# First feed-forward layer on split float16 operands, in a layer of two feed-forwards around an attention

## The chip, the core and the metric

The kernel runs on one core of a Trainium2 chip. The core has a matrix engine (PE, TensorE; its weight loads are listed apart as PEld), a vector engine (DVE, VectorE), a scalar engine (ACT, ScalarE), a general engine (POOL, GpSimd) and queues for data movement (SP). Each engine runs its own list of instructions in order, and engines wait for each other by semaphores. The matrix engine writes to PSUM, and ACT or DVE carry what lies there into SBUF. The metric is the device time of one execution in microseconds (us).

## What is computed

The input x has 2 sequences of 2048 rows with 256 channels. The reference adds half a feed-forward of the normalised rows, an attention of the normalised rows, and half a second feed-forward with the same weights:

```python
def _ffn(x, ...):
    gf = _global_net(x.mean(axis=1, keepdims=True), ...)
    out = x
    for _ in range(3):
        tf = _coupling_net(out, ...)          # 256 -> 256 -> 128 -> 64 -> 1, gelu between, sigmoid behind
        combined = 0.7 * gf + 0.3 * tf
        coupling = 0.1 + adaptive_range * (combined - 0.5) * 2.0
        out = out + coupling * _twist(out)    # four quarters swapped, two negated
    return out
x = x + 0.5 * _ffn(_layernorm(x), ...)
x = x + _attn(_layernorm(x), ...)
x = x + 0.5 * _ffn(_layernorm(x), ...)
```

The first layer is linear in `out`, and a twist applied twice is the negative of what it started from. So the kernel multiplies by the first-layer weights `w1` only once per tile: `y` is the state times `w1`, `z` the twisted state times `w1`, and each cycle replaces y by y + c z and z by z - c y with the coupling c of every row.

## The kernel before

The program has three blocks one after the other: the first feed-forward (about 0 to 176 us of the trace, into whose end the projections of the attention reach), the attention (to about 934 us), and the second feed-forward (to the end). Both feed-forwards come from one function, `ffn` (L140).

A feed-forward works on 8 tiles of 512 rows; four tiles are one sequence. A tile goes through these steps:

- **Normalise** (`normalise`, L617, DVE): four blocks of 128 rows, with mean and variance from earlier statistics.
- **Turn** (`turn_normed`, L325, PE): the rows are transposed in float32 into one PSUM area, `ps_turn`, in two pairs of blocks. A pair may be overwritten by the next tile only when it has been copied.
- **Copy** (`keep_normed`, L445, ACT): four operations bring the turned tile into `xn_ch` in float32, one half with the sign of the twist, and add up the sum of each channel. These sums give the mean (`mean_of`, L628 and L630, DVE) that the small global net needs (`global_layer`, L337 to L343, PE).
- **Units** (`unit`, L347 to L358, PE): unit (tile, 0) is y, unit (tile, 1) is z. A unit has 2 halves of output channels, each of 2 float32 products of 128x512 (`w1`, and `w1_neg` for the negated half); the trace shows each float32 product as two passes, so a unit is 8 passes of L358. ACT copies a half at a time (`keep_unit`, L476).
- **Three cycles**, which are jobs (tile, cycle), 24 in all, in the list `order` (L156). A job is: gelu of y (L489, ACT), second layer (L396, PE), gelu (L555), third layer (L386, PE), gelu (L541), gate product (L373 and L377, PE), the two tanh (L499 and L501, ACT). If a further cycle follows, DVE makes the new y and z (`rotate`, L652 to L671). Behind the last cycle the rows' new values follow from four factors per row (`last_coupling`, L709 to L720, `shift`, L512 on ACT, `finish`, L735).

Nothing schedules by itself: PE runs a loop over steps n = 0 to 26. In step n it does the gate product of job n-3, the third layer of job n-2, the global net if it stands there, the second layer of job n-1, then the units of `units_at[n]` and the turning of tiles of `norm_at[n]`. Two units stand ahead of step 0, two in each of steps 0 and 1, one each in steps 2 and 3, and one in each of steps 8 to 15, tiles 4 to 7. Tile 4 is turned in step 2, tiles 5 and 6 in step 3, tile 7 in step 4. ACT and DVE run lists made in the same way; `rotate(n - 3)` stands in DVE's step n. So rotations 0 to 3, of the first cycle of tiles 0 to 3, stand in steps 3 to 6, and the mean of the second sequence in step 6 ahead of rotation 3.

In the second feed-forward tiles 0 and 1 are normalised before its block begins, by the attention block, which also made its `w1_neg` and its statistics (`next_moments`, behind a wait on `rows_counted`). The attention also uses the memory of `xn_ch`, as two float16 areas.

## Time and profile before

| | us |
|---|---|
| median of 3 runs | 1112.15 (1108.09 to 1114.36) |
| the profiled execution | 1110.22 |
| its span | 1108.0 |
| PE busy | 1020.2 |
| DVE busy | 737.6 |
| ACT busy | 663.2 |

Span is the time between the first and the last instruction of the profiled execution; 2.2 us of its time lie around it. Busy times are of the whole span, so they mix the three blocks. The granted clock of PE is given as a share of its full 2.4 GHz: 1.00 is that level, 0.50 is 1.2 GHz; the mean over the span is 0.979. In the views, `x8` counts instructions that stand in one row, and "idle before" in square brackets is the time for which the engine stood still ahead of a row, with what ended it.

### The profile page before, as it was taken

The numbers are of one execution on the slowest core, as the hardware profiler recorded it, in microseconds if no ns is written. First come the engines' busy times: TensorE is split into PE (matmuls) and PEld (weight loads), VectorE is DVE, ScalarE is ACT, GpSimd is POOL, SyncE is SP. The second block draws the span as 40 slices with busy tenths as digits, with TensorE's granted clock in tenths as the row PEclk, the third lists the DMA queues.
The fourth block names the chain that finished last, engine by engine and source line by source line (L and its number), as shares of the span: only waits on it lengthen the run. The fifth ranks groups of instructions, "written<-read, shape, count | busy, mean of one in ns | idle before, by whom it ended". The sixth has DMA issues, their size and how long they took to land. (4 is left out here: it accounts for less than half of the span.)

```text
span 1108.0 us, 41906 instructions
## 1 busy us (share of the span) xinstructions
PE 1020.2 (92%) x18127; PEld 678.5 (61%) x18127; DVE 737.6 (67%) x1705; ACT 663.2 (60%) x1321; POOL 178.2 (16%) x212
## 2 busy tenths in 40 slices
PE   5999989899889999999999999999999998999983
PEld 3454445444357777777777677777777775454441
DVE  6287798996447566665756566675666665087587
ACT  3786787765354645545455555546455454686787
POOL 2400001233321121212112121211212110000000
PEclk9999989999979999999999999999999999999997
DMA  7000000455621111112111111211111100000012
GB/s 236 1 1 1 1 1 18 183 192 208 208 51 27 43 37 34 45 28 50 30 42 38 32 46 28 51 27 43 37 35 44 28 4 2 0 1 2 19 58 77
DMA packets 86646, 55.62 MB, mean 50 GB/s; under 512 B 54336, under 2 KB 78912, under 8 KB 85312
## 3 DMA queue, kind: packets, MB, share of 16 engines
q1 hardware_dynamic: 85936, 52.68, 15.8%
q8 instruction: 144, 2.36, 0.9%
q14 instruction: 38, 0.31, 0.1%
q10 hardware_dynamic: 528, 0.26, 0.1%
HBM read 27.50 MB, written 25.17 MB: 48 GB/s over the span
## 5 line engine op out<-in xcount | busy, mean ns | idle before, releaser
L2089 DVE TENSOR_TENSOR feats<-pair,gmask 128x1024 f32<-128x1024 f32 x120 | 147.0, 1225 | 128.9 <-PE pair L1728 128.9
L1969 ACT ACTIVATE probs<-pair 128x1024 f32<-128x1024 f32 x120 | 121.7, 1015 | 134.5 <-PE pair L1809 134.5
L2069 DVE TENSOR_REDUCE neg_max<-pair 128x4 bf16<-128x640 f32 (+1 forms) x128 | 103.5, 809 | 48.6 <-PE pair L1680 38.3
L396 PE MATMUL ffn_ps<-ffn_act,packed 128*128 128x512 f32 x192 | 97.0, 628 | 0.0
L1556 POOL TENSOR_TENSOR qf_low<-qf,qf_high 128x512 f16<-128x512 f32 x32 | 37.3, 1167 | 369.5 <-ACT qf_high L1954 369.5
L358 PE MATMUL ffn_ps<-xn_ch,packed 128*128 128x512 f32 x192 | 92.1, 603 | 0.0
L1728 PE MATMUL pair<-qf_high,kf_high 32*128 32x128 f16 x992 | 90.3, 215 | 1.6 <-DVE v_ext L2040 0.8
L1728 PE MATMUL pair<-qf_low,kf_high 32*128 32x128 f16 x992 | 90.0, 215 | 0.0
L1728 PE MATMUL pair<-qf_high,kf_low 32*128 32x128 f16 x992 | 90.0, 215 | 0.0
L1755 PE MATMUL ps_local<-probs,v_ext 128*32 128x128 f32 x1984 | 68.7, 279 | 9.5 <-ACT probs L1969 7.7
L1755 PE MATMUL ps_global<-feats,v_ext 128*32 128x128 f32 x1984 | 74.4, 279 | 0.4 <-issue 0.2
L1809 PE MATMUL pair<-q_high,k_mix 32*128 32x128 f16 x992 | 69.3, 215 | 0.0
L1809 PE MATMUL pair<-q_low,k_mix 32*128 32x128 f16 x992 | 69.3, 215 | 0.0
L1074 POOL TENSOR_TENSOR qk_split<-ffn_yz,qk_split 128x1024 f16<-128x1024 f32 x16 | 34.2, 2141 | 209.3 <-ACT qk_split L1256 209.3
L476 ACT ACTIVATE ffn_yz<-ffn_ps 128x512 f32<-128x512 f32 x64 | 37.8, 597 | 45.8 <-PE ffn_ps L358 45.5
L1755 PEld LDWEIGHTS ps_local<-probs,v_ext 128*32 128x32 f32 x1984 | 50.9, 111 | 21.3 <-ACT probs L1969 13.1
L358 PEld LDWEIGHTS ffn_ps<-xn_ch,packed 128*128 128x128 f32 x192 | 36.7, 194 | 44.2 <-issue 44.2
L1755 PEld LDWEIGHTS ps_global<-feats,v_ext 128*32 128x32 f32 x1984 | 51.7, 110 | 14.0 <-DVE feats L2089 7.7
L1946 ACT ACTIVATE qf<-pair 128x512 f32<-128x512 f32 x32 | 19.1, 597 | 68.4 <-PE pair L1636 68.4
L489 ACT ACTIVATE ffn_act<-ffn_y_next,packed 128x512 f32<-128x512 f32 x64 | 46.4, 726 | 19.6 <-DVE ffn_y_next L671 10.3
L396 PEld LDWEIGHTS ffn_ps<-ffn_act,packed 128*128 128x128 f32 x192 | 33.0, 192 | 38.6 <-issue 31.6
L1544 POOL TENSOR_TENSOR kf_low<-kf,kf_high 128x512 f16<-128x512 f32 x32 | 36.9, 1154 | 119.7 <-ACT kf_high L1934 119.7
(268 smaller groups left out, 2473.2 us busy)
## 6 DMA issues: line engine op xcount, KB each, us to landing
log_blk<-log_k SPq DMA_DIRECT2D x31, 256.0 KB, 3.0
x_tok<-L_attn_x_dram SPq DMA_DIRECT2D x8, 512.0 KB, 8.2
k_strips<-qk_split SPq DMA_DIRECT2D x32, 128.0 KB, 2.3
q_strips_high<-qk_split SPq DMA_DIRECT2D x32, 128.0 KB, 2.3
q_strips_low<-qk_split SPq DMA_DIRECT2D x32, 128.0 KB, 2.3
log_k<-ffn_yz SPq DMA_DIRECT2D x4, 1024.0 KB, 4.2
log_k<-ffn_y_next SPq DMA_DIRECT2D x4, 1024.0 KB, 4.2
k_mix<-k_strips SPq DMA_DIRECT2D x32, 128.0 KB, 2.7
```

Source lines behind the costliest of these rows:

```text
L358: m = nc.tensor.matmul(ps1[:, m_ch, :], w[:, m_ch * P:(m_ch + 1) * P], state(h, tile), start=(i == 0), stop=(i == 1))
L396: nc.tensor.matmul(ps2[:, :], w2[:, k, :], act1[:, k, :], start=(k == 0), stop=(k == MCH - 1)).then_inc(l2_done, 1)
L476: nc.scalar.activation(yz[:, slot(tile), which, m_ch, :], ps1[:, m_ch, :], ACT.Copy)\
L489: nc.scalar.activation(act1[:, m_ch, :], src, ACT.Gelu, bias=b1[:, m_ch:m_ch + 1]).then_inc(gelu1_done, 1)
L1544: nc.gpsimd.tensor_tensor(kf_low[:, n % RING, :, :], kf32[:, :, :], kf_high[:, n % RING, :, :], ALU.subtract).then_inc(kf_low_ready, 1)
L1556: nc.gpsimd.tensor_tensor(qf_low[:, n % 2, :, :], qf32[:, n % 2, :, :], qf_high[:, n % 2, :, :], ALU.subtract).then_inc(qf_low_ready, 1)
L1728: m = nc.tensor.matmul(dst[:, bank, (2 * gi + side) * P:(2 * gi + side + 1) * P], kf[strip(r), at, group, :], qf[strip(r), n % 2, group, : ...
L1755: m = nc.tensor.matmul(bank[strip(r), g * P:(g + 1) * P], v_ext[:, at, g * PER_G + r, :], weights[:, 2 * half + r // ROWS, head, side, :], ...
L1809: m = nc.tensor.matmul(dst[:, bank, (2 * gi + side) * P:(2 * gi + side + 1) * P], k_mix[strip(r), group, at, :], q[strip(r), n % 3, group, :],
L1969: nc.scalar.activation(probs[:, g, :, :, :].rearrange("p h s q -> p (h s q)"), src.rearrange("p h s q -> p (h s q)"), ACT.Exp)\
L2069: nc.vector.tensor_reduce(neg_max[:, ROWS * rows:ROWS * (rows + 1), GS * half:GS * (half + 1)], pairs[Q_PAIR[g]][:, :, :].rearrange("p b ( ...
L2089: m = nc.vector.tensor_tensor(feats[:, g, :, :, :].rearrange("p h s q -> p h (s q)"), src.rearrange("p h s q -> p h (s q)"), flat(gmask[:, ...
```

## The change

The float32 array `xn_ch` becomes `x_parts`, two float16 arrays of the same bytes: `x_high`, what ACT copies from PSUM, now rounded to float16, and `x_low`, the rest, PSUM minus `x_high`. The rest is made by a new function of DVE, `low_normed`: four operations of 128x256 per tile, two per pair of blocks, each pair behind ACT's copies of it. Since it reads `ps_turn`, turning the next tile waits for `low_normed` of the tile before (`xn_low_kept`) and no longer for ACT's copy (`xn_kept`).

The weights `w1`, multiplied by 64, are split the same way once, in `split_weights` (three operations, with waits between, in place of `negate_weights`), into `w1_parts`: three weight matrices (two halves and the negated one) with a high and a low part each. Both feed-forwards use them, so the attention no longer makes a negated copy. Its `next_moments` waits on `ctx_ready` in place of `rows_counted`, which is gone.

A unit has, per half of output channels, six float16 products: for each of the two terms high times high, high rows times low weights, and low rows times high weights. The last two are those on `x_low`, and wait for it. ACT's copy of a unit divides by 64.

`low_normed` stands in DVE's list by hand: in the first feed-forward, tiles 0 to 2 each behind the normalising of the next tile and tile 3 ahead of the mean; in the second, tiles 0 and 1 behind the normalising of tiles 2 and 3, tiles 2 and 3 ahead of the mean; in both, by the table `lows_at`, tile 4 ahead of rotation 0, tiles 5 and 6 behind it, tile 7 ahead of rotation 2.

```diff
+        x_parts = sb("x_parts", [P, HALVES, 2 * NBLK * P], F16)
+        x_high, x_low = x_parts[:, :, 0:NBLK * P], x_parts[:, :, NBLK * P:2 * NBLK * P]
+
+        W1_SCALE = 64.0
+        w1_parts = sb("w1_parts", [P, 3, 2, D1], F16)
...
+            lows_at = {3: ((4,), (5, 6)), 5: ((7,), ())}
...
-                                    pe.wait_ge(xn_kept, 4 * (tile - 1) + 2 * pair + 2)
+                                    pe.wait_ge(xn_low_kept, 4 * (tile - 1) + 2 * pair + 2)
...
-                            terms = ([(w1[:, 0, :], 0), (w1[:, 1, :], 1)] if which == 0
-                                     else [(w1[:, 0, :], 1), (w1_neg[:, :], 0)])
+                            terms = ((0, 0), (1, 1)) if which == 0 else ((0, 1), (2, 0))
+                            passes = [(w, 0, h, part) for w, h in terms for part in (0, 1)] + [(w, 1, h, 0) for w, h in terms]
...
-                                for i, (w, h) in enumerate(terms):
-                                    m = nc.tensor.matmul(ps1[:, m_ch, :], w[:, m_ch * P:(m_ch + 1) * P],
-                                                         state(h, tile), start=(i == 0), stop=(i == 1))
+                                for i, (w, x_part, h, w_part) in enumerate(passes):
+                                    if i == 4 and m_ch == 0:
+                                        pe.wait_ge(xn_low_kept, 4 * (tile + 1))
+                                    m = nc.tensor.matmul(ps1[:, m_ch, :], w1_parts[:, w, w_part, m_ch * P:(m_ch + 1) * P],
+                                                         state(x_part, h, tile), start=(i == 0), stop=(i == 5))
...
-                                        xn_ch[:, h, blk * P:(blk + 2) * P].rearrange("p (j c) -> p j c", j=2),
+                                        x_high[:, h, blk * P:(blk + 2) * P].rearrange("p (j c) -> p j c", j=2),
...
-                                nc.scalar.activation(yz[:, slot(tile), which, m_ch, :], ps1[:, m_ch, :], ACT.Copy)\
+                                nc.scalar.activation(yz[:, slot(tile), which, m_ch, :], ps1[:, m_ch, :], ACT.Copy,
+                                                     scale=1.0 / W1_SCALE)\
...
-                        def negate_weights():
-                            nc.vector.tensor_scalar(w1_neg[:, :], w1[:, 1, :], -1.0, None, ALU.mult).then_inc(w_ready, 1)
+                        def split_weights():
+                            high = mark(nc.vector.tensor_scalar(w1_parts[:, 0:2, 0, :], w1, W1_SCALE, None, ALU.mult))
+                            dve.wait_ge(inner, high)
+                            low = mark(nc.vector.scalar_tensor_tensor(w1_parts[:, 0:2, 1, :], w1, W1_SCALE, w1_parts[:, 0:2, 0, :],
+                                                                      ALU.mult, ALU.subtract))
+                            dve.wait_ge(inner, low)
+                            nc.vector.tensor_scalar(w1_parts[:, 2, :, :], w1_parts[:, 1, :, :], -1.0, None, ALU.mult)\
+                                .then_inc(w_ready, 1)
+
+                        def low_normed(tile):
+                            for pair in range(2):
+                                blk = tile * BLK_T + 2 * pair
+                                dve.wait_ge(xn_kept, 4 * tile + 2 * pair + 2)
+                                for h, scale in ((0, ones_col), (1, twist_sign)):
+                                    at = (slice(None), h, slice(blk * P, (blk + 2) * P))
+                                    nc.vector.scalar_tensor_tensor(
+                                        x_low[at].rearrange("p (j c) -> p j c", j=2), ps_turn[:, pair, :, h * P:(h + 1) * P],
+                                        scale[:, 0:1], x_high[at].rearrange("p (j c) -> p j c", j=2), ALU.mult, ALU.subtract)\
+                                        .then_inc(xn_low_kept, 1)
                         def mean_of(b):
                             dve.wait_ge(xn_kept, 4 * TILES_B * (b + 1))
...
-                            negate_weights()
+                            split_weights()
                             statistics_of(*parts[2])
                             deviations(1)
                             normalise(1)
+                            low_normed(0)
                             statistics_of(*parts[3])
                             deviations(2)
                             normalise(2)
+                            low_normed(1)
                             deviations(3)
                             normalise(3)
+                            low_normed(2)
                             low, high = parts[4]
                             statistics_of(low, low + 2 * BLK_T)
+                            low_normed(3)
                             mean_of(0)
                             statistics_of(low + 2 * BLK_T, high)
                         else:
                             for tile in range(STARTED, TILES_B):
                                 normalise(tile)
+                                low_normed(tile - STARTED)
                             statistics_of(*parts[1])
+                            for tile in range(TILES_B - STARTED, TILES_B):
+                                low_normed(tile)
                             mean_of(0)
...
+                            for tile in lows_at.get(n, ((), ()))[0]:
+                                low_normed(tile)
                             if 3 <= n < JOBS + 3 and order[n - 3][1] < CYCLES - 1:
                                 rotate(n - 3)
+                            for tile in lows_at.get(n, ((), ()))[1]:
+                                low_normed(tile)
...
-                                    dve.wait_ge(rows_counted, BLK_B)
+
+                                    dve.wait_ge(ctx_ready, BLK_B + 1)
                                     for blk in range(BLK_B):
                                         a = nc.vector.bn_aggr(start["moments"][:, blk, :], stats[:, blk, :])
                                     a.then_inc(next_counted, 1)
-                                    nc.vector.tensor_scalar(start["w1_neg"][:, :], w1[:, 1, :], -1.0, None, ALU.mult)
```

The order of instructions shows three places; line numbers are those of each kernel. First, DVE at the start of the first feed-forward, where `w_neg` was made. Before:

```order
L130 TENSOR_SCALAR gain<-packed 128x1
L622 TENSOR_SCALAR ffn_w_neg<-packed 128x256
L599 BN_STATS stats<-x_tok 128x6 x4
L602 BN_AGGR ffn_moments<-stats 128x2 x4
L607 RECIPROCAL ffn_rstd<-ffn_std 128x4
L617 TENSOR_SCALAR ffn_y_next<-x_tok,ffn_moments,ffn_rstd 128x256 x4
L599 BN_STATS stats<-x_tok 128x6 x4
```

Now:

```order
L135 TENSOR_SCALAR gain<-packed 128x1
L631 TENSOR_SCALAR w_parts<-packed 128x2x256
L633 SCALAR_TENSOR_TENSOR w_parts<-packed,w_parts 128x2x256
L636 TENSOR_SCALAR w_parts<-w_parts 128x512
L608 BN_STATS stats<-x_tok 128x6 x4
L611 BN_AGGR ffn_moments<-stats 128x2 x4
L616 RECIPROCAL ffn_rstd<-ffn_std 128x4
L626 TENSOR_SCALAR ffn_y_next<-x_tok,ffn_moments,ffn_rstd 128x256 x4
L645 SCALAR_TENSOR_TENSOR x_parts<-ffn_ps_turn,ones_col,x_parts 128x256
L645 SCALAR_TENSOR_TENSOR x_parts<-ffn_ps_turn,twist_sign,x_parts 128x256
...
L608 BN_STATS stats<-x_tok 128x6 x4
```

Three operations on the weights stand where one stood, ahead of the statistics and the normalising of tile 1 (`ffn_y_next`), and behind that normalising the low part of tile 0 (`x_parts` from `ps_turn`, four rows of which two are shown).

Second, DVE around rotation 0 (its five rows begin with `ffn_c_now`), in both feed-forwards. Before:

```order
L617 TENSOR_SCALAR ffn_y_next<-x_tok,ffn_moments,ffn_rstd 128x256 x12
L652 TENSOR_SCALAR ffn_c_now<-ffn_gate,gain,ffn_base 128x512
L656 TENSOR_TENSOR ffn_c_times<-ffn_yz,ffn_c_now 128x1024
L663 TENSOR_TENSOR ffn_y_next<-ffn_yz,ffn_c_times 128x1024
L666 TENSOR_TENSOR ffn_c_times<-ffn_yz,ffn_c_now 128x1024
L668 TENSOR_TENSOR ffn_yz<-ffn_yz,ffn_c_times 128x1024
L617 TENSOR_SCALAR ffn_y_next<-x_tok,ffn_moments,ffn_rstd 128x256 x4
L652 TENSOR_SCALAR ffn_c_now<-ffn_gate,gain,ffn_base 128x512
```

Now, with four rows of low parts for each tile, cut:

```order
L626 TENSOR_SCALAR ffn_y_next<-x_tok,ffn_moments,ffn_rstd 128x256 x12
L645 SCALAR_TENSOR_TENSOR x_parts<-ffn_ps_turn,ones_col,x_parts 128x256
L645 SCALAR_TENSOR_TENSOR x_parts<-ffn_ps_turn,twist_sign,x_parts 128x256
...
L678 TENSOR_SCALAR ffn_c_now<-ffn_gate,gain,ffn_base 128x512
L682 TENSOR_TENSOR ffn_c_times<-ffn_yz,ffn_c_now 128x1024
...
L694 TENSOR_TENSOR ffn_yz<-ffn_yz,ffn_c_times 128x1024
L645 SCALAR_TENSOR_TENSOR x_parts<-ffn_ps_turn,ones_col,x_parts 128x256
L645 SCALAR_TENSOR_TENSOR x_parts<-ffn_ps_turn,twist_sign,x_parts 128x256
...
L626 TENSOR_SCALAR ffn_y_next<-x_tok,ffn_moments,ffn_rstd 128x256 x4
L678 TENSOR_SCALAR ffn_c_now<-ffn_gate,gain,ffn_base 128x512
```

Between the normalising of tiles 4 to 6 and rotation 0 stands the low part of tile 4, and between rotation 0 and the normalising of tile 7 stand those of tiles 5 and 6, eight operations in all.

Third, PE in step 3: third and second layer, unit (3, 1), the turning of tiles 5 and 6. Before:

```order
L386 MATMUL ffn_ps<-ffn_act,packed 64x256 x2
L396 MATMUL ffn_ps<-ffn_act,packed 128x512 x2
L358 MATMUL ffn_ps<-xn_ch,packed 128x512
L358 MATMUL ffn_ps<-xn_ch,ffn_w_neg 128x512
...
L325 MATMUL ffn_ps_turn<-ident,ffn_y_next 128x128 x16
L373 MATMUL ffn_ps<-ffn_act,w_rep 128x256 x2
```

Now:

```order
L394 MATMUL ffn_ps<-ffn_act,packed 64x256 x2
L404 MATMUL ffn_ps<-ffn_act,packed 128x512 x2
L366 MATMUL ffn_ps<-x_parts,w_parts 128x512 x12
L331 MATMUL ffn_ps_turn<-ident,ffn_y_next 128x128 x16
L381 MATMUL ffn_ps<-ffn_act,w_rep 128x256 x2
```

Four float32 products have become twelve float16 ones; the turning of tiles 5 and 6 stands where it stood, but the second of them is now behind the low part of tile 5, which stands behind rotation 0 on DVE.

## Rows read from the trace of the kernel before

**Rows 1.** The page, busy time: us, share of the span, instructions.

```profile
PE 1020.2 (92%) x18127; PEld 678.5 (61%) x18127; DVE 737.6 (67%) x1705; ACT 663.2 (60%) x1321; POOL 178.2 (16%) x212
```

**Rows 2.** The page, costliest groups: line, engine, operands, count | busy, mean ns | idle before.

```profile
L358 PE MATMUL ffn_ps<-xn_ch,packed 128*128 128x512 f32 x192 | 92.1, 603 | 0.0
```

**Rows 3.** The chain of waits, second feed-forward: start us, us, what.

```profile
949.16 6.97 PE ffn_ps L358 x16
...
971.52 1.09 PE ffn_ps_turn L325 x8
...
1002.99 3.43 PE ffn_ps L358 x8
...
1034.44 0.58 PE ffn_ps L386 x4
...
1047.81 0.58 PE ffn_ps L386 x4
```

**Rows 4.** Timeline of PE, attention projections: start us, us, line, operands [idle before].

```profile
184.60 0.38 PE L1167 MATMUL ffn_ps<-xn_ch,w_q_high 128*128 128x512 f16 x1
...
186.97 0.38 PE L1167 MATMUL ffn_ps<-xn_ch,w_q_high 128*128 128x512 f16 x1
```

**Rows 5.** Single lines of DVE: duration ns min/median/max, first and last start, forms.

```profile
L1310 DVE TENSOR_TENSOR xn_ch<-ffn_ps_turn,xn_ch x16: 677/680/690, 178.6 to 271.7; 128x512 f16<-128x512 f32 x16
...
L2040 DVE SCALAR_TENSOR_TENSOR v_ext<-pair,attn_kept x32: 411/414/415, 302.5 to 892.3; 128x256 f32<-128x256 f32 x32
...
L1129 DVE SCALAR_TENSOR_TENSOR w_q_low<-stage_rows,w_q_high x1: 683/683/683, 82.7 to 82.7; 128x512 f16<-128x512 f32 x1
...
L617 DVE TENSOR_SCALAR ffn_y_next<-x_tok,ffn_moments,ffn_rstd x56: 403/407/414, 9.7 to 981.5; 128x256 f32<-128x256 f32 x56
```

**Rows 6.** Timeline of DVE in the second feed-forward, normalising (L617) and rotations (from L652).

```profile
970.08 4.02 DVE L617 TENSOR_SCALAR ffn_y_next<-x_tok,ffn_moments,ffn_rstd 128x256 f32<-128x256 f32 x12
974.76 0.55 DVE L652 TENSOR_SCALAR ffn_c_now<-ffn_gate,gain,ffn_base 128x512 f32<-128x512 f32 x1 [0.66 <-ACT ffn_gate L499]
...
980.50 1.39 DVE L617 TENSOR_SCALAR ffn_y_next<-x_tok,ffn_moments,ffn_rstd 128x256 f32<-128x256 f32 x4 [0.15 <-PE ffn_ps_turn L325]
984.42 0.55 DVE L652 TENSOR_SCALAR ffn_c_now<-ffn_gate,gain,ffn_base 128x512 f32<-128x512 f32 x1 [2.54 <-ACT ffn_gate L499]
...
990.10 0.55 DVE L652 TENSOR_SCALAR ffn_c_now<-ffn_gate,gain,ffn_base 128x512 f32<-128x512 f32 x1
...
995.91 0.55 DVE L652 TENSOR_SCALAR ffn_c_now<-ffn_gate,gain,ffn_base 128x512 f32<-128x512 f32 x1
```

**Rows 7.** Timeline of DVE at the start of the first feed-forward.

```profile
11.99 0.29 DVE L622 TENSOR_SCALAR ffn_w_neg<-packed 128x256 f32<-128x256 f32 x1
...
29.43 0.17 DVE L628 TENSOR_REDUCE ffn_mean<-ffn_block_sums 128x2 f32<-128x16 f32 x1 [5.66 <-ACT xn_ch L445]
```

**Rows 8.** Timeline of PE in the first feed-forward: turning, mean, second and third layers.

```profile
62.50 0.63 PE L325 MATMUL ffn_ps_turn<-ident,ffn_y_next 128*128 128x128 f32 x4 [0.82 <-ACT xn_ch L445]
...
77.32 0.61 PE L337 MATMUL ffn_ps_turn<-ffn_mean,packed 128*128 128x1 f32 x4 [0.26 <-DVE ffn_mean L630]
...
81.66 0.65 PE L386 MATMUL ffn_ps<-ffn_act,packed 128*64 128x256 f32 x4 [0.94 <-ACT ffn_act L555]
...
151.77 0.70 PE L373 MATMUL ffn_ps<-ffn_act,w_rep 64*128 64x256 f32 x4 [1.41 <-ACT ffn_act L541]
...
154.35 1.12 PE L386 MATMUL ffn_ps<-ffn_act,packed 128*64 128x256 f32 x4 [1.54 <-ACT ffn_act L555]
```

**Rows 9.** Windows: length, busy (instructions) of each engine, granted clock, DMA share, GB/s.

```profile
153.00:160.00 7.00, 5.65 (x12) 2.27 (x14) 6.89 (x12) 4.98 (x11) 0.00 (x0) 0.56 0.00 0
...
1007.39:1020.76 13.37, 13.37 (x53) 6.22 (x52) 11.46 (x37) 8.67 (x18) 0.00 (x0) 1.00 0.00 1
...
1034.43:1047.80 13.37, 13.37 (x56) 6.22 (x55) 7.70 (x19) 10.64 (x24) 0.00 (x0) 1.00 0.11 39
```

More of the change, by code:

```diff
@@ L67, in macaron_kernel @@
         x_tok = sb("x_tok", [P, NBLK + 1, DM], F32)
-        xn_ch = sb("xn_ch", [P, HALVES, NBLK * P], F32)
+        x_parts = sb("x_parts", [P, HALVES, 2 * NBLK * P], F16)
+        x_high, x_low = x_parts[:, :, 0:NBLK * P], x_parts[:, :, NBLK * P:2 * NBLK * P]
+        W1_SCALE = 64.0
+        w1_parts = sb("w1_parts", [P, 3, 2, D1], F16)
         ident = sb("ident", [P, P], F32)
@@ L133, in starting_arrays @@
         def starting_arrays(scope):
-            return dict(w1_neg=sb("ffn2_w1_neg", [P, D1], F32, scope),
-                        y_next=sb("ffn2_y_next", [P, TILES_B, MCH, TILE], F32, scope),
+            return dict(y_next=sb("ffn2_y_next", [P, TILES_B, MCH, TILE], F32, scope),
                         moments=sb("ffn2_moments", [P, NBLK, 2], F32, scope),
@@ L220, in ffn @@
                 start = start or {}
-                w1_neg = start["w1_neg"] if start else sb(name + "_w1_neg", [P, D1], F32, scope)
                 yz = sb(name + "_yz", [P, TILES_B, 2, MCH, TILE], F32, scope)
@@ L262, in ffn @@
                 rstd_done = sem(name + "_rstd_done", scope)
-                w_ready = sem(name + "_w_ready", scope)
+                w_ready = sem(name + "_w_ready", scope) if first else None
+                xn_low_kept = sem(name + "_xn_low_kept", scope)
                 xn_ready = sem(name + "_xn_ready", scope)
@@ L293, in ffn, with state @@
                                  gelu1_done=gelu1_done, gelus=MCH * JOBS)
-                def state(h, tile):
-                    return xn_ch[:, h, tile * TILE:(tile + 1) * TILE]
+                def state(part, h, tile):
+                    return (x_high, x_low)[part][:, h, tile * TILE:(tile + 1) * TILE]
                 def xn_tok(tile):
@@ L870, in first_ffn_and_attention @@
                 b_qf = sb("b_qf", [P, HEADS * FEAT], F32, scope)
-                x_parts = xn_ch[:, :, :].bitcast(F16)
-                x_high, x_low = x_parts[:, :, 0:NBLK * P], x_parts[:, :, NBLK * P:2 * NBLK * P]
                 STRIPS = (NBLK // BLK_T, PER_G, 2, DH, 2, HALVES, TILE)
@@ L1501, in attention_blocks @@
                         cleared = S("cleared")
-                        rows_counted, next_counted = S("rows_counted"), S("next_counted")
-                        next_std, next_rstd = S("next_std"), S("next_rstd")
+                        next_counted, next_std, next_rstd = S("next_counted"), S("next_std"), S("next_rstd")
                         qk_loaded = [S(f"qk_loaded{i}") for i in range(3)]
@@ L2172, in statistics @@
                                     dve.wait_ge(y_ready, n + 1)
-                                    nc.vector.bn_stats(stats[:, n, :], row_of(n)).then_inc(rows_counted, 1)
+                                    nc.vector.bn_stats(stats[:, n, :], row_of(n))
                                 dve.wait_ge(cleared, 3)
```

## The prediction

> **What bounds the kernel now.** I read the page's busy shares first [rows 1], then the chain of waits through the second feed-forward, then the engines' timelines and windows where the chain changes engine. TensorE (PE) is busy for 92% of the span, but that is an average over the attention stage, which the change leaves alone but for one small operation of VectorE (DVE), and two feed-forwards of some 175 us. Only the latter count, and inside them only the places where PE itself is waited for.
>
> The groups of instructions show what is replaced: 192 half-passes of the first layer in one group, 92.1 us busy, 603 ns each [rows 2]; the other 64 of the 256 (32 units of 8) have the negated weights and a group of their own. Their durations overlap, so 603 is not the price. The chain gives it: one unit lies on it with 3.43 us, two back to back with 6.97 [rows 3]. It has eleven single units (3.43 to 3.45) and two such pairs, 15 of the 16, so nearly every unit of the second feed-forward is on the path as it stands. The question is how much of it stays there when units shrink.
>
> Each feed-forward has three stretches. Stretch A, up to the turning of tile 4, which starts at T: seven units and the setup. T is 971.52 us in the second [rows 3]; in the first it is 52.81, and what follows has the same distances from T in both. Stretch B, some 28 us after T: four rotations on DVE, one unit. Stretch C, steps 8 to 15: eight units, PE without a gap. What follows C has no unit, and DVE and ScalarE (ACT) are dense there.
>
> **The units.** A unit was 4 float32 products, 8 half-passes, 3.43 us [rows 3]. Now it is 12 float16 products of 128x512, each with other weights. The attention stage has exactly this: 12 such products with weights that change every time begin at 184.60 and the last starts at 186.97 [rows 4], so 2.37/11 = 0.216 us each, and 12 x 0.216 = 2.59. A unit falls by 3.43 - 2.59 = 0.84 us; 32 units by 27 us if all stayed on the path. That weight loads would stick out is excluded by these rows, whose loads change as often.
>
> **Low parts on DVE.** Each tile gets four new operations, 128x256, that read PSUM and write float16. No row has that form. The nearest: 128x256 from PSUM to float32, 0.414 each; 128x512 from PSUM to float16, 0.680 each; both are durations of one, and neighbours overlap [rows 5]. The normalisation has 0.407 each by the same view [rows 5], but twelve in a row take 4.02 us [rows 6], 0.335 each. So four take 4 x 0.335 = 1.34, at most 4 x 0.414 = 1.66 if nothing overlaps, at least 1.29 (two of the 128x512 ones, for the same elements, less 0.07 of overlap as between two of the twelve). I take 1.4, nearest to the twelve. Eight tiles in two feed-forwards: 22 us of new DVE work. No gain of its own is possible in it: it only adds.
>
> The Trainium skill (VectorE: DVE Perf Modes, section on the TRN2 errata) prices a read from PSUM at 120 cycles and one per element at 0.96 GHz; for 256 elements I estimate from it 0.39 us, 1.57 a tile. By that the forecast would be some 1.6 us later; the overlapped rows above decide here.
>
> **Stretch A.** In the second feed-forward T hangs on the units of steps 0 and 1: ACT copies the last one, loads two tables, DVE normalises, then tile 4 is turned. Four units, -4 x 0.84 = -3.4; the seventh unit runs beside that chain and gives nothing. The two units before step 0 alternate with turns and copies of ACT: they may give up to 1.7, but turning tile t now waits for DVE's low part of tile t-1 instead of ACT's copy, and the mean stands behind the low part of tile 3. Between -1.0 (half of that low part done while ACT copies the other half) and +1.4; I take 0, what lies between. In the first feed-forward DVE's timeline has the price: it idles 5.66 us ahead of the mean, which PE needs next [rows 7]. New work there is four low parts, 5.6, and the splitting of the weights. That replaces one negation of 0.29 [rows 7] by three operations of 128x512: one like 0.684 [rows 5], two cheaper ones, a wait between each, about 1.45; bounds 1.3 (0.684 and two of 0.3) and 2.0 (three of 0.684). So 5.6 + 1.45 - 0.29 = 6.8 less 5.66 is +1.1, and with a wait for ACT's last copy +1.2; between 0 and +2.4. The negation for the second feed-forward that leaves the attention stage is 0.3 of DVE where PE is the bound, and the wait put in its place is for work long done: nothing.
>
> So T comes 3.4 earlier in the second and 2.2 in the first feed-forward.
>
> **Stretch B.** Read DVE's timeline [rows 6] as distances from T. Before: normalising of tiles 4 to 6 ends at T+2.6; rotation 0 starts at T+3.2, waiting for ACT's gate; normalising tile 7 at T+9.0; rotation 1 at T+12.9, again after 2.54 us of idling for the gate; rotation 2 at T+18.6, directly behind; then the mean, which PE's step 7 waits for until T+24.5 (77.32 in the first) [rows 8]; rotation 3 at T+24.4. A rotation lasts 5.7.
> Now: low part of tile 4 from T+2.6 to T+4.0; rotation 0 until T+9.7; low part of 5 until T+11.1. Only then is the second half of tile 6 turned, about T+11.7 (PE waited 0.82 there for ACT before [rows 8], now some 2.3 for DVE). The low part of 6 has to wait for ACT's copies of it and ends near T+13.6; normalising tile 7 until T+14.9. Rotation 1 starts there, not at T+12.9: the 2.54 us of idling hid part of the new work. Rotation 1 until T+20.6, low part of 7 until T+22.0, rotation 2 until T+27.6, the mean, rotation 3 at T+27.8 in place of T+24.4. So the stretch is 3.4 us longer, DVE being what it ends on, and the unit in it gives nothing, as PE waits anyway. Were every low part on the path it would be 4 x 1.4 = 5.6; were all hidden, 0.
>
> Queued behind PE's new wait (turning of tile 6) are the gate product of job 1 and the second layer, which the rotation waits for: that is the path just walked.
>
> **Stretch C.** Two steps take 1047.81 - 1034.44 = 13.37 us before [rows 3], all of it PE. With two units they become 13.37 - 1.68 = 11.69. ACT is busy for 10.64 of 13.37, DVE for 7.70 in that window and 11.46 in an earlier one [rows 9]: both fit, the last barely. So 8 x 0.84 = -6.7 on the path. Behind step 15 the later rotations and finishes start earlier by as much, as they are fed by it. PE no longer being full there, its two-step time could not fall below ACT's 10.64.
>
> **Sum.** First feed-forward: +1.2 - 3.4 + 3.4 - 6.7 = -5.5. Second: -3.4 + 3.4 - 6.7 = -6.7. Together -12.2. The profiled execution took 1110.2 us (span 1108.0); 1098.0 is what it would become, and since the median of the runs, 1112.15, is 1.9 above it, 1099.9: I say **1100 us**, or 1.1% less. A difference of 0.5% (1106.6 or 1117.7) is about what a measurement of this kernel can tell from no change.
>
> **Rivals.**
> 1. *The clock falls in stretch B.* PE would wait some 3 us at the mean in step 7, run less than 4 us, and wait another 1.5 for rotation 3. At 151 us PE waits 1.41, does one small step and waits 1.54 [rows 8], and from there the granted clock is 0.56 over 7 us, its lower level, 1.2 GHz, for most of it [rows 9]. Against it: waits of 0.26 and 0.94 at the place itself, before [rows 8], are not followed by one. 5 to 7 us at half speed cost 2.5 to 3.5 us in each feed-forward: 1100 + 5 = 1105. The Trainium skill (TensorE: Matmul & The Clock Gate, section on HAM oscillation) says that waits between bursts of matmuls put the gate back and that the next burst starts slow; by that this rival holds, and the trace agrees at 151 us.
> 2. *DVE is the bound in stretch C too.* The window with 11.46 us of DVE work against 11.69 leaves 0.2 [rows 9]. If that work takes longer beside a denser PE, two of the four pairs of steps give nothing: 2 x 3.4 us lost. With low parts at 1.66, 4 x 0.26 in each feed-forward: 2.1. So 1100 + 8.9 = 1109.
> 3. *More stays on the path.* If DVE's new work hides wholly in the idle time before rotations, 3.4 + 3.4 more is gained, with the starting units of the second feed-forward 8.5: 1091.5. With all 32 units it is 1112 - 27 = 1085.
> 4. *Slower: the clock stays down.* Steps of C at the lower level: 12 products take 2 x 2.59 = 5.18, longer than the 3.43 of before, and the rest of the steps doubles too. Every us at half speed loses half a us, so the gain of 6.1 per feed-forward is gone from 12 us at that level on; 25 us, half of C, lose 2 x 12.5 against 12.2: 1125. For it: the waits of rival 1 come just ahead. Against it: C has no gaps, and the fall at 153 us ended after 7 us although the work there is thinner.
> That the change doesn't do what it says is excluded for the units by rows 4; only their place on the path is in doubt.
>
> **How the numbers follow.** The walk as it stands 0.46 (1096 to 1103), rival 1 0.25 (1102 to 1107), rival 2 0.10 (1105 to 1112), rival 3 0.12 (1085 to 1095), rival 4 0.07. Leaving out rival 4, half of 3 and half of 2 gives 1092 to 1109. Faster by over 0.5%: the walk, nine tenths of rival 1 (0.22), none of 2, all of 3, 0.80; slower: rival 4, 0.07; the rest 0.13.
>
> **What would show it.** A unit of 2.6 us (3.4 would end the argument); rotation 3 some 3.4 us further from the turning of tile 4 than before, with low parts ahead of rotations 0 and 2; two steps of stretch C at 11.7 us; the granted clock at 1.00 from T+20 to T+40, where rival 1 has about 0.5; in the first feed-forward the mean about 1.2 later than 29.43. The prediction is wrong if stretch C is set by DVE or ACT, or if T does not move by the units ahead of it.

## The result and the profile after

The changed kernel takes 1106.13 us (1100.26 to 1113.12, 20 runs) against 1111.68 of the kernel before beside it: ratio 0.9957, interval 0.9938 to 0.9977, 4.8 us less (the medians differ by 5.6). Forecast were 12.2 less. The time lies in the range, at rival 1's 1105; the gain is two fifths of the forecast. Measured once more (e8 below) the ratio is 0.9977, with an interval that reaches 1.0002, so the gain is small and barely clear of noise.

The page, busy time and the first layer's group (for [rows 1, 2]):

```profile
PE 1005.4 (91%) x18255; PEld 673.5 (61%) x18255; DVE 762.3 (69%) x1770; ACT 663.5 (60%) x1321; POOL 178.0 (16%) x212
...
L366 PE MATMUL ffn_ps<-x_parts,w_parts 128*128 128x512 f16 x384 | 92.8, 396 | 0.0
```

DVE has 25 us more; 22 and about 1 for the weights were forecast. PE has only 15 less, where 32 shorter units make 27. The chain of waits, second feed-forward (for [rows 3]), starts with two units back to back and ends with two steps of stretch C, third layer (L394) to third layer:

```profile
949.05 5.20 PE ffn_ps L366 x24
...
997.68 3.62 PE ffn_ps L404 x4
...
1005.22 2.59 PE ffn_ps L366 x12
...
1020.78 0.58 PE ffn_ps L394 x4
...
1032.46 0.58 PE ffn_ps L394 x4
```

A unit has 2.59 us, two steps 1032.46 - 1020.78 = 11.68: both as forecast, to 0.01. But a second layer (L404) that takes 1.91 elsewhere on this chain takes 3.62 at 997.68. The timeline of PE (for [rows 8]), second feed-forward:

```profile
934.68 1.97 PE L331 MATMUL ffn_ps_turn<-ident,ffn_y_next 128*128 128x128 f32 x8 [2.26 <-DVE x_parts L645]
936.44 4.83 PE L366 MATMUL ffn_ps<-x_parts,w_parts 128*128 128x512 f16 x12
941.11 1.04 PE L331 MATMUL ffn_ps_turn<-ident,ffn_y_next 128*128 128x128 f32 x8
941.99 2.75 PE L366 MATMUL ffn_ps<-x_parts,w_parts 128*128 128x512 f16 x12
...
967.93 1.09 PE L331 MATMUL ffn_ps_turn<-ident,ffn_y_next 128*128 128x128 f32 x8 [0.99 <-DVE ffn_y_next L626]
...
978.51 1.94 PE L331 MATMUL ffn_ps_turn<-ident,ffn_y_next 128*128 128x128 f32 x8 [2.56 <-DVE x_parts L645]
...
995.19 1.10 PE L394 MATMUL ffn_ps<-ffn_act,packed 128*64 128x256 f32 x4 [1.66 <-ACT ffn_act L564]
```

Behind PE's new waits for low parts (2.26 and 2.56 us) the same turning takes 1.95 in place of 1.04, and the first unit 4.83 in place of 2.75. In the first feed-forward PE waits 2.47 for the mean and 2.56 for the low part of tile 5:

```profile
32.17 0.61 PE L343 MATMUL ffn_ps<-ffn_mean,packed 128*128 128x1 f32 x4 [2.47 <-DVE ffn_mean L656]
...
63.93 1.94 PE L331 MATMUL ffn_ps_turn<-ident,ffn_y_next 128*128 128x128 f32 x8 [2.56 <-DVE x_parts L645]
```

Windows around these places show the granted clock, the third figure from the right:

```profile
31.00:38.00 7.00, 5.83 (x22) 2.58 (x23) 4.33 (x21) 2.68 (x5) 5.66 (x14) 0.76 0.01 2
62.00:74.00 12.00, 10.07 (x38) 6.47 (x38) 10.29 (x18) 6.45 (x20) 0.00 (x0) 0.57 0.01 1
932.00:941.00 9.00, 6.74 (x24) 3.48 (x23) 6.98 (x32) 4.46 (x17) 0.00 (x0) 0.62 0.00 0
977.00:982.00 5.00, 3.49 (x22) 2.99 (x24) 3.42 (x8) 2.47 (x11) 0.00 (x0) 0.66 0.00 0
994.00:1003.00 9.00, 7.43 (x28) 3.87 (x29) 8.66 (x11) 5.40 (x11) 0.00 (x0) 0.62 0.00 0
```

These are five falls, that is stretches in which the granted clock goes to its lower level, 1.2 GHz; windows at the same places of the kernel before show 1.00. The wait of 2.26 us ahead of the first fall of the second feed-forward is for the low part of tile 0, which stands behind the normalising of tile 2 on DVE:

```profile
932.46 1.38 DVE L626 TENSOR_SCALAR ffn_y_next<-x_tok,ffn_moments,ffn_rstd 128x256 f32<-128x256 f32 x4 [1.41 <-PE ffn_ps_turn L331]
933.76 0.48 DVE L645 SCALAR_TENSOR_TENSOR x_parts<-ffn_ps_turn,ones_col,x_parts 128x256 f16<-128x256 f32 x1
```

DVE around rotations 0 and 1 (for [rows 6]; turning of tile 4 is at T = 967.93):

```profile
970.43 0.48 DVE L645 SCALAR_TENSOR_TENSOR x_parts<-ffn_ps_turn,ones_col,x_parts 128x256 f16<-128x256 f32 x1
970.83 0.47 DVE L645 SCALAR_TENSOR_TENSOR x_parts<-ffn_ps_turn,twist_sign,x_parts 128x256 f16<-128x256 f32 x1
...
972.00 0.54 DVE L678 TENSOR_SCALAR ffn_c_now<-ffn_gate,gain,ffn_base 128x512 f32<-128x512 f32 x1
...
980.69 0.48 DVE L645 SCALAR_TENSOR_TENSOR x_parts<-ffn_ps_turn,ones_col,x_parts 128x256 f16<-128x256 f32 x1 [1.54 <-ACT x_parts L453]
...
982.39 1.38 DVE L626 TENSOR_SCALAR ffn_y_next<-x_tok,ffn_moments,ffn_rstd 128x256 f32<-128x256 f32 x4
983.68 0.54 DVE L678 TENSOR_SCALAR ffn_c_now<-ffn_gate,gain,ffn_base 128x512 f32<-128x512 f32 x1
...
996.55 0.55 DVE L678 TENSOR_SCALAR ffn_c_now<-ffn_gate,gain,ffn_base 128x512 f32<-128x512 f32 x1
```

Four low parts take 972.00 - 970.43 = 1.57 us, 0.39 each, and rotation 3 comes at T+28.6. Read from such rows, the stretches of both feed-forwards (us; first / second). "Start" is the start of the span in the first and the first turning on PE in the second, "mean" is the first mean's product on PE, T is the turning of tile 4, and the last stretch runs from rotation 3 to the end of the last unit. The last column adds up all eight; kernels named e1 to e11 are those of the next section.

| kernel | start to mean | mean to T | T to rotation 3 | rotation 3 to last unit | sum |
|---|---|---|---|---|---|
| before | 29.86 / 13.98 | 22.95 / 22.96 | 24.40 / 24.39 | 57.82 / 57.83 | 254.2 |
| changed | 32.17 / 17.08 | 21.18 / 19.49 | 28.88 / 28.62 | 51.07 / 52.68 | 251.2 |
| changed, second profile (e8) | 31.46 / 16.99 | 19.49 / 19.49 | 28.63 / 28.62 | 52.78 / 52.63 | 250.1 |
| units only (e1) | 28.90 / 12.28 | 19.50 / 19.49 | 23.55 / 23.55 | 51.07 / 51.07 | 229.4 |
| low parts only (e2) | 31.74 / 17.91 | 22.96 / 22.97 | 28.26 / 28.55 | 59.37 / 57.82 | 269.6 |
| changed, with fills (e3) | 32.34 / 14.76 | 19.50 / 19.50 | 28.16 / 28.15 | 51.53 / 51.54 | 245.5 |
| the same again (e11) | 31.63 / 14.76 | 19.50 / 19.49 | 28.15 / 28.15 | 51.53 / 51.54 | 244.8 |
| fills and order (e10) | 31.42 / 14.75 | 19.50 / 19.49 | 26.87 / 26.87 | 51.87 / 51.87 | 242.6 |

What lies outside the stretches is between 848 and 858 us in these profiles, so the sums compare the kernels better than single spans do.

### The profile page after: what moved, and what is told of

It reads as the page before. It is cut to its first block and busy times, and to the rows that moved or that the text cites. A ratio compares the mean times of both kernels' runs of the same rounds, so it can differ in the third digit from the quotient of the medians.

```text
span 1103.2 us, 42227 instructions
## 1 busy us (share of the span) xinstructions
PE 1005.4 (91%) x18255; PEld 673.5 (61%) x18255; DVE 762.3 (69%) x1770; ACT 663.5 (60%) x1321; POOL 178.0 (16%) x212
## 3 DMA queue, kind: packets, MB, share of 16 engines
q1 hardware_dynamic: 85936, 52.68, 15.8%
## 5 line engine op out<-in xcount | busy, mean ns | idle before, releaser
L404 PE MATMUL ffn_ps<-ffn_act,packed 128*128 128x512 f32 x192 | 100.6, 648 | 0.0
L366 PE MATMUL ffn_ps<-x_parts,w_parts 128*128 128x512 f16 x384 | 92.8, 396 | 0.0
L366 PEld LDWEIGHTS ffn_ps<-x_parts,w_parts 128*128 128x128 f16 x384 | 39.0, 102 | 55.4 <-issue 19.4
L404 PEld LDWEIGHTS ffn_ps<-ffn_act,packed 128*128 128x128 f32 x192 | 34.1, 198 | 40.1 <-issue 33.1
```

The costliest lines, as they stand in the source:

```text
L366: m = nc.tensor.matmul(ps1[:, m_ch, :], w1_parts[:, w, w_part, m_ch * P:(m_ch + 1) * P], state(x_part, h, tile), start=(i == 0), stop=(i = ...
L404: nc.tensor.matmul(ps2[:, :], w2[:, k, :], act1[:, k, :], start=(k == 0), stop=(k == MCH - 1)).then_inc(l2_done, 1)
```

## The experiments

The theory after the first look: units save what was reckoned; the low parts give it back by DVE's time, and again by the waits of PE behind which the clock falls. Rival: shorter units meet another bound.

**Units without low parts** (e1), from the changed kernel. It leaves the low rows out: nothing makes them, and the products that read them read the high rows once more.

```diff
-                                    pe.wait_ge(xn_low_kept, 4 * (tile - 1) + 2 * pair + 2)
+                                    pe.wait_ge(xn_kept, 4 * (tile - 1) + 2 * pair + 2)
...
-                            for pair in range(2):
+                            for pair in ():
```

> The changed kernel without the low parts of the rows: no operation of VectorE for them, the turning of a tile waits for ScalarE's copy as before, and the two of six products that read them read the high parts once more (this part of the product is left out, the twelve products stay). Theory: the units save 0.84 us each wherever PE is waited for, and what gives most of it back is the low parts, by their own time on VectorE and by the waits of PE behind which the clock falls. Then nothing new waits here: stretch A of the second feed-forward -1.7 and -3.4, stretch C -6.7, the first feed-forward -3.4 and -6.7, +1.2 for the split weights: about 20 us below the kernel before, 1091 (1088 to 1096), granted clock in both feed-forwards as before. Rival: denser and shorter units themselves change PE's clock or leave ScalarE as the bound; then it stays within 5 us of the changed kernel, 1101 to 1108, and the clock falls at 32 and 63 us also without low parts.

1084.71, ratio 0.9744 (0.9716 to 0.9772): 27.3 us less, 6 below what was expected. The rival falls: the time is far from its 1101 to 1108, and the granted clock of this profile has no fall at the five places. By the stretches it is 24.8 less. In the second feed-forward fifteen of the sixteen units pay some 0.85 each, also the two ahead of step 0 (-1.70) and the one between T and rotation 3 (-0.84). The seventh, ahead of T, gives nothing, as forecast: the mean to T gains 3.47, four units of five. In the first feed-forward the start gains 0.96 in place of 1.70; the split weights stand there. That 27.3 is so near to 32 x 0.84 is therefore in part chance. The chain of this kernel there, second feed-forward:

```profile
949.27 1.09 PE ffn_ps_turn L331 x8
...
953.84 2.60 PE ffn_ps L364 x12
956.46 0.60 ACT ffn_yz L482
957.06 3.65 ACT x_parts L451 x16
960.71 0.59 ACT ffn_gate L506
961.33 0.56 DVE ffn_c_now L676
```

From the unit the chain goes over ACT's copies and the gate straight to rotation 1, with no low part between.

**Low parts without new units** (e2), from the kernel before: `low_normed` and its places added, the wait of turning on it.

```diff
-                                    pe.wait_ge(xn_kept, 4 * (tile - 1) + 2 * pair + 2)
+                                    pe.wait_ge(xn_low_kept, 4 * (tile - 1) + 2 * pair + 2)
```

> The kernel before with its float32 units, and the low-part operations of the change added (same places, same waits of PE for them, output to a scratch area that nobody reads; w1 is not split). Theory: with the clock falling behind the new waits they cost what the changed kernel shows: 2.3 and 3.1 us at the starts, 4.5 and 4.2 between the turning of tile 4 and rotation 3, some of it less where long units fill the waits: +9 to +14 against the kernel before, 1121 to 1126. Rival, only the VectorE time on the path as predicted: 1.2 + 3.4 + 3.4 = +8, 1120, with a granted clock of 1.00 in these places. If they hide: within 3 us.

1125.37, ratio 1.0128 (1.0097 to 1.0158): 13.4 us more. Apart, the two parts make -27.3 + 13.4 = -13.9; together -5.6 by the medians. So the low parts cost some 21 us beside short units, 8 more than beside long ones. This profile has falls of the clock too, at 81 to 89, 945 to 949 and 992 to 1000 us, so 13.4 is not the price of DVE's time alone.

**Fills in PE's waits** (e3), from the changed kernel; `fill` is a product that nobody reads, 0.47 us. The kernel before already has four ahead of the first mean.

```diff
+                        fill(3 if first else 4, ps1[:, 1, :])
                         turn_normed(1)
...
+                                if n in (7, 8):
+                                    fill(3 if n == 7 else 2, ps3)
                                 third_layer(n - 2)
...
-                                fill(4, ps3)
+                                fill(8 if first else 6, ps3)
...
+                                        fill(3, ps2)
                                     global_layer(b, GLOBAL_STEPS[b].index(n))
...
+                                if tile == 6:
+                                    pe.wait_ge(gelu2_done, n)
+                                    fill(5, ps2)
                                 turn_normed(tile)
```

> The changed kernel with matmuls that nobody reads, put into PE's new waits: 3 and 4 ahead of turning tile 1, 8 and 6 (4 before) ahead of the first mean, 5 ahead of turning tile 6, 3 and 2 ahead of the third layers of steps 7 and 8, 3 ahead of the second mean. 0.47 us each at full clock. Nothing else is changed, so VectorE's work and all waits stay. Theory that the fall of the clock costs: the windows at 32 to 37, 63 to 73, 933 to 940, 978 to 981 and 995 to 1002 us come back to 1.00, and 5 to 8 us of the time with them: 1098 to 1101. Rival, VectorE's chain sets the time in all these places and the slow PE beside it costs nothing: within 2 us of the changed kernel or slower by the fills, 1105 to 1109.

1100.44, ratio 0.9886 (0.9854 to 0.9918); a second time (e11) 1100.29, 0.9909 (0.9888 to 0.9930).

> The kernel with all fills once more, beside the two above on the same chip: 1100.4 (1098 to 1103).

The five windows of e3, the later three at the same places of this kernel's time:

```profile
31.00:38.00 7.00, 5.94 (x30) 2.72 (x28) 4.51 (x20) 3.16 (x6) 5.80 (x13) 1.00 0.01 2
62.00:74.00 12.00, 11.50 (x75) 6.82 (x75) 10.74 (x20) 10.48 (x30) 0.00 (x0) 1.00 0.00 0
926.00:935.00 9.00, 8.32 (x48) 5.33 (x47) 7.36 (x33) 6.39 (x25) 0.00 (x0) 1.00 0.00 0
971.00:977.00 6.00, 5.89 (x42) 3.63 (x40) 4.85 (x11) 5.39 (x16) 0.00 (x0) 1.00 0.00 0
988.00:997.00 9.00, 9.00 (x47) 5.17 (x46) 8.70 (x11) 3.92 (x11) 0.00 (x0) 1.00 0.00 0
```

With DVE's work and all waits for data in place and the clock held (the fills ahead of tile 6 add a wait of PE for ACT's gelu), some 6 us come back: 5.7 and 5.8 by the medians, and the sum of the stretches goes from 251.2 and 250.1 to 245.5 and 244.8. That the falls cost is shown.

**Where the low parts cost** (e4): only those of tiles 0 to 3; those of tiles 4 to 7 are left out.

```diff
-                            for pair in range(2):
+                            for pair in (range(2) if tile in (0, 1, 2, 3) else ()):
```

> The changed kernel with low parts only for tiles 0 to 3 in both feed-forwards; tiles 4 to 7 turn behind ScalarE's copy as before, and their units read the high parts twice (their low parts are left out). It takes the low parts out of the stretch between the turning of tile 4 and rotation 3, and leaves those of the starts. Theory: that stretch goes back to 24.4 us in both feed-forwards, with the clock at 1.00 in it, and 4.5 + 4.2 and 1 to 3 us of clock behind it are gone: 1094 to 1098. Rival, the starts cost most: 1102 to 1105. With the run without any low parts this gives the two shares.

1094.22, ratio 0.9831 (0.9795 to 0.9866). Of the 21.4 us between the changed kernel and the units alone, 11.9 go with the low parts of tiles 4 to 7, and 9.5 with those of the starts; 7.3 of these lie in the stretch from start to mean itself (31.36 and 17.07 against 28.90 and 12.28). By the sums of the stretches the shares are 13.4 to 14.5 and 7.3.

**Which falls cost** (e5 and e6): the fills of e3, once only at the starts, once only from T on; the changed kernel beside them (e8).

> The changed kernel with fills only at the starts of the feed-forwards: 3 and 4 ahead of turning tile 1, 4 and 2 more ahead of the first mean. Theory: the clock's falls at 32 and 933 us cost 1.7 us (mean to turning of tile 4 in the first feed-forward, 21.18 to 19.50) and 2.3 us (start to mean in the second, 17.08 to 14.76), as all fills together showed there: about 4 us, 1102. Those in the rotations stay. Rival, the falls in the rotations are what counted: 1105 to 1107.

> The changed kernel with fills only in the stretch of the rotations (ahead of turning tile 6, the third layers of steps 7 and 8, the second mean). Theory: turning of tile 4 to rotation 3 falls from 28.9 and 28.6 to 28.2, and the slow second layer at 997 us in the second feed-forward comes back to 1.9 us: about 2 us together, 1104, the starts staying as in the changed kernel. Rival, these falls cost most of the 5.8 us: 1101.

> The changed kernel itself, beside the three above on the same chip: 1106 (1103 to 1109), with the clock falling at the start of either feed-forward and in the stretch of the rotations again.

Starts: 1102.21, 0.9925 (0.9900 to 0.9950). From T on: 1107.1, 0.9958 (0.9938 to 0.9979). Changed kernel: 1109.1, 0.9977 (0.9952 to 1.0002). The falls at the starts look the dearer ones: only e5's interval lies below that of the changed kernel, and its stretches add up to 245.7 in place of 250.1. From T on the stretch falls to 28.16 as expected and the sum to 249.0, but a gain of 2 us can't be told from none by the intervals of these times.

**Fewer operations** (e7): all fills, two more places with fills, and two operations of 128x512 in place of four for tiles 0, 1, 4, 5, 7.

```diff
+                            if tile in (0, 1, 4, 5, 7):
+                                dve.wait_ge(xn_kept, 4 * tile + 4)
...
+                                        ps_turn[:, :, :, h * P:(h + 1) * P].rearrange("p q j c -> p (q j) c"),
```

> All fills, 3 and 2 more ahead of the third layers of steps 20 and 21 of the first feed-forward, where the kernel before has a fall of the clock too, and the low parts of tiles 0, 1, 4, 5 and 7 made by two operations of 128x512 in place of four of 128x256. If four short ones have a fixed cost of PSUM of 0.12 us each (0.39 apart), a tile costs 1.32 in place of 1.57: three of these tiles lie on the path in each stretch of rotations, 0.75 us each, the starts somewhat less, 2 us in all; the clock in steps 20 to 24 another 1 to 3: 1096 to 1098. If their cost goes by elements alone: 1099 to 1101.

1102.86, 0.9931 (0.9909 to 0.9954): not better than the fills alone, against the expectation; the stretches add up to 247.2, 2 us more. The operations are cheaper, 0.67 apart:

```profile
976.43 0.75 DVE L651 SCALAR_TENSOR_TENSOR x_parts<-ffn_ps_turn,ones_col,x_parts 128x512 f16<-128x512 f32 x1
977.10 0.74 DVE L651 SCALAR_TENSOR_TENSOR x_parts<-ffn_ps_turn,twist_sign,x_parts 128x512 f16<-128x512 f32 x1
979.71 0.48 DVE L662 SCALAR_TENSOR_TENSOR x_parts<-ffn_ps_turn,ones_col,x_parts 128x256 f16<-128x256 f32 x1 [1.86 <-ACT x_parts L460]
```

A tile takes 1.34 and not 1.57, but its first pair of blocks is free only at the end. Turning tile 6 and ACT's copies start later, DVE waits 1.86 for them in place of 1.08 with the fills alone, and rotation 1 comes at T+15.9 in place of 15.3. In the second feed-forward the start to the mean, too, is longer, 15.67 in place of 14.76.

**One row moved on DVE** (e9, and with the fills e10): normalising tile 7 goes into the 1.54 us in which DVE waits for ACT's copies of tile 6.

```diff
-            lows_at = {3: ((4,), (5, 6)), 5: ((7,), ())}
+            lows_at = {3: ((4,), (5,)), 4: ((6,), ()), 5: ((7,), ())}
```

> The changed kernel with one row moved on VectorE: the normalising of tile 7 stands ahead of the low part of tile 6, and no longer behind it. VectorE waits 1.54 us there for ScalarE's copies of tile 6, and the normalising takes 1.3. Theory that VectorE's chain sets the end of this stretch: rotation 1 comes at 14.4 us from the turning of tile 4 and rotation 3 at 27.3 in place of 15.75 and 28.6, 1.3 us in each feed-forward, 2.6 in all, 1103.5 if the clock falls as often as in the changed kernel. Rival, ScalarE's gate or PE's slow turning is what rotation 1 waits for: less than 0.5 us each, 1105 to 1109.

> The same with all fills of the third run. Rotation 3 at 26.9 us from the turning of tile 4 in place of 28.16; 2.5 us less than the kernel with the fills alone, so about 1098, the granted clock at 1.00 from 30 to 140 us and in the second feed-forward up to its last stretch. If the fills are now too long for the shorter wait of PE: 1099 to 1101.

e9: 1103.10, 0.9931 (0.9906 to 0.9957); the intervals of the changed kernel overlap with this one. Rotation 3 comes at T+27.7 in the second feed-forward (27.3 was expected); in the first it stays at 28.9, behind a fall of the clock from 63 to 74 us. e10: 1098.85, 0.9893 (0.9868 to 0.9918), rotation 3 at T+26.87 in both, as expected. It has the lowest median of the kernels that leave nothing out, 12 us below the kernel before; against the fills alone (1100.29) the difference is within the intervals.

## Why the prediction was wrong on the size, step by step

Two things in the sum failed: the start of the second feed-forward, put at nothing, and the granted clock, which the sum left at 1.00 everywhere. In the stretches of the table the forecast of -12.2 became -3.0 (-4.1 in the second profile). With the fills it is -8.7 and -9.4: so some 5.5 us are the clock, and the other 3 the starts and the low parts, which were sized too small, with 0.8 of fills in stretch C.

- **The unit** (3.43 to 2.59, 0.84 each): right; 2.59 on the chain, and some 0.85 for each unit on the path in e1.
- **Stretch C** (two steps in 11.69): right, 11.68. The first feed-forward gained 6.75 there; the second 5.15, as 995 to 1003 us ran at the lower clock. In the second profile both lost some of it (52.78 and 52.63), and with the fills neither lost to the clock.
- **Mean to T** (-3.4): right in the second, 22.96 to 19.49. In the first -1.77: the fall at 32 us, behind the late mean, took the other half: it is -3.45 with the fills, and -3.46 in the second profile, which has no fall there.
- **The starts** (+1.2 and 0): this step failed. Measured +2.31 and +3.10 (+1.60 and +3.01 in the second profile). The first is within its bounds of 0 and +2.4: with 1.57 for a tile its own sum gives +1.9. In the second one the term was taken as zero between -1.0 and +1.4, with the two units to pay for the low parts. PE waits 2.26 for the first low part, which stands behind the normalising of tile 2, and then runs a turning and a unit at half speed. A low part ahead of that normalising was not tried. With the clock held it is +0.78, inside the bounds: the other 2.3 are the clock, and no rival named this place.
- **Low parts, 1.4 a tile**: mis-sized, 1.57 measured, nearer to the upper bound. The value came from twelve overlapped operations that read SBUF, not PSUM. The estimate from the Trainium skill (VectorE: DVE Perf Modes, section on the TRN2 errata) was 0.39 an operation: the trace agrees, 0.39 from start to start. By the same figures of the Trainium skill I estimate 0.66 for 128x512, and e7 shows 0.67. To take the row that was nearest by shape alone was the mistake; the row of 128x256 that reads PSUM (0.414) has no two operations one behind the other.
- **T to rotation 3** (+3.4): +3.76 with the clock held, +4.5 and +4.2 without. The walk over DVE named the path rightly, even the wait of 2.3 at turning tile 6 (2.56 measured) and ACT's copies of that tile. It did not ask what the clock does behind that wait.
- **Rival 1** named the mechanism, but was placed at step 7 of both feed-forwards. There it came in the second one alone, from 995 to 1003 us, behind a wait of 1.66 for ACT (for the mean PE waited 0.38, not 3). Three of the other falls came behind the waits for low parts, which the walk itself contained, and one behind the late mean (2.47 us idle ahead of 32.17). Its price, 5 us, is near the 5.7 between the changed kernel and e3, but that is luck: from T on, where it was placed, the fills bring 1.1 to 2.1 by the stretches (e6), and most of the rest comes from the starts. The chance of 0.25 was too low: a wait of over 2 us had been worked out at turning tile 6, and the kernel before has a fall behind waits of 1.41 and 1.54 [rows 8, 9].
- Behind the waits of 2.26, 2.47 and 2.56 us the matmuls ran at half speed; behind those of 0.99 and 1.10 us in the same profile they did not. The Trainium skill's rule (TensorE: Matmul & The Clock Gate, section on HAM oscillation), cited for rival 1, tells this of waits for DMA; the trace agrees for the longer ones of these waits for DVE.

So 12.2 were forecast for a clock that stays. With the clock held e3 and e11 gained 11.6 and 10.6 by the medians, the changed kernel as it stands 5.6 and, in e8, 1.3. That nearness of e3 to the forecast is in part luck: inside the stretches, which the forecast is about, the gain with the fills is 8.7 and 9.4, and the rest lies in time that no step of the prediction named. The runs of the changed kernel show the clock as well: in 32 of them the mean granted clock lies between 0.957 (1111.3 us) and 0.974 (1100.3), 0.965 on average, against 0.977 in 51 runs of the kernel before. Within each of the two sets the time is some 7.4 us shorter for each 0.01 by which the clock is higher, which makes 9 us for the 0.012 between the averages. This is a correlation, and it counts falls in the attention too; the runs with fills are the test. Open is why the same program has its falls at other places from run to run: the second profile has none at 32 us, though PE waits 2.43 there, and has one from 78 to 86 us that the first has not.

## What to carry to other kernels

Work out what an engine does during a new wait, and what its clock does behind it. On PE the waits of 2.3 to 2.6 us were followed by falls that cost 2.3 us more at the start of the second feed-forward and 1.7 behind the first mean, where PE's work was the path, but 0.5 to 0.7 between T and rotation 3, where DVE's was. Parts measured apart (-27.3 and +13.4) need not add up to the whole (-5.6): of the 8 us between, the fills take back some 6. The rest may be work that long units hid, as the unit between T and rotation 3 pays 0.85 without low parts and nothing with them; this was not separated. Work that frees a buffer may be better done in the pieces in which the next engine takes it, even if larger pieces cost less (e7; one run).

## What was not expected of the hardware

An operation of DVE of 128x256 that reads PSUM and writes float16 starts 0.39 us behind the one before it, against 0.335 for the normalising, another operation, which reads SBUF [rows 6]. With twice the elements it is 0.67, so by these two figures I estimate that some 0.11 of each does not grow with the elements. And one program's time moved between 1100.3 and 1113.1 us with its mean granted clock, more than the change itself is worth.
